# GpSimd's weight-splitting subtractions get a second wait, on VectorE's progress through attention

## The chip, the cores and the metric

The kernel runs on one core of one Trainium2 chip. The metric is the device time of one execution in microseconds; lower is better. The kernel before the change took 1028.33 us (median of three runs, 1024.11 to 1029.22).

## What is computed

The reference is one layer of an audio tower on 8 sequences. Everything is float32.

```python
h = conv(x)                 # stride-2, kernel-2 convolution, plus the mean of the pair, then a layernorm
h = h + attn(layernorm(h))  # 8 x 375 tokens, width 256, 16 heads of 64, causal mask, softmax
h = h + moe(layernorm(h))   # 8 experts, top 1: (a * sigmoid(g)) @ w2 + b2, with a, g = split(x @ w1 + b1)
```

## The kernel before

The program has two phases. Phase one works through the 8 sequences ("batches", b = 0 to 7), 375 tokens each as three tiles of 125 (`TP`, `NT`). Phase two runs the tokens, sorted by expert, through the expert weights in 31 slots of 128 rows.

Matrix products of phase one and two are done in a split form (`mm3`): an operand is kept as a high half, rounded to the format fp32r, and a low half, which is what the rounding lost. So the weights of all experts have to be split too. That is done in the background of phase one: per batch one expert, in 12 chunks of 128x512 (k = 0 to 11). A chunk goes through four hands:

- SyncE's queue (SP) loads it into `raw[:, k % 4, :]` (`load_chunk`, L389 and L394), but only when the chunk four places back has been stored,
- ScalarE copies it to `raw_hi`, rounding (its `split`, L586), two chunks in each of the pairs 0 to 5,
- GpSimd writes `raw - raw_hi` over `raw` (its `split`, L521), this case's twelve subtractions a batch,
- SP stores both halves to HBM (`store_chunk`, L402), where phase two reads them.

SP issues in a fixed order: load k, store k-2, load k+1, store k-1, and so on, so load k+1 stands behind the wait of store k-2.

A batch has 8 "pairs" p = 0 to 7 of heads 2p and 2p+1. The order in which each engine does its part of a pair is written out by hand (`UNITS` and each engine's `emit`):

- TensorE (PE): scores of the pair into PSUM, `values` of the pair before the last, then projection units (q, k, v, conv, output projection, transposes for the norms, router) with the two `transposes` of the previous pair's heads between them. Scores of pair p+1 wait until `probsT` of the previous pair's two heads has been taken by ScalarE and VectorE.
- VectorE (DVE): `mask_max` for both heads (six instructions, L861, that read the scores in PSUM and the mask in SBUF), `aT_lo` (L890), a unit, a copy of transposed probabilities from PSUM (L877), the division of head 2p (`divide`: L867 and three L872, SBUF to SBUF), another unit and copy, the division of head 2p+1. In pair 3 the layernorm's `z` is made (`normalise`, L818, three instructions) right behind the division of head 6, in pair 5 `n1` (L818) right behind the division of head 10. The router's choice (`choose`, L828 to L834) stands at the end of pair 5.
- ScalarE (ACT): `aT_hi` (L586, waits for `values`), the exponentials of head 2p (L630, wait for the three masked tiles), copies out of PSUM (L586), the exponentials of head 2p+1, more copies, the two chunks.
- GpSimd (POOL): in order the twelve chunk subtractions, and between them three small powers (`rstd`, L532, L536, L543), `scale_shift` of the next batch (L344 and L348, wait for `z`), and three indirect DMAs (L558) that write the previous batch's rows.

The semaphore `masked` counts the instructions of `mask_max`, 48 a batch; `probs_ready` counts the divided heads, 16 a batch; `nth(batch, per, k)` is `batch * per + k + 1`. `stand_alone(engine)` adds one to a semaphore that nobody waits for, so that the waits around it stay separate instructions.

Of the kernel before, what the change touches and what calls it, by code (L numbers as in the profile page):

```python
# [29 lines left out]
TP, NT = 125, 3  # L30
LP = L + 1
H, HD = 16, 64
# [47 lines left out]
def tower(nc, xT, conv_w, conv_b, gamma, beta, w_qkv, w_out, router_w, router_b,  # L80
          w1, b1, w2, b2, out):
    ctx = ExitStack()
    with ctx:  # L83
# [23 lines left out]
        def sem(name):  # L107
            return ctx.enter_context(nc.semaphore(name))
# [152 lines left out]
        scores_done, masked = sem("scores_done"), sem("masked")  # L261
        exp_done, rinv_made, probs_ready = sem("exp_done"), sem("rinv_made"), sem("probs_ready")
# [32 lines left out]
        def nth(batch, per, k):  # L295

            return batch * per + (k + 1)
# [18 lines left out]
        def phase_one(engine, emit):  # L316

            emit(-1, (1,))
            emit(0, (0, 1))
            with engine.Fori(1, B - 1) as b:  # L320
                emit(b, (-1, 0, 1))
            emit(B - 1, (-1, 0))
            emit(B, (-1,))
# [17 lines left out]
        def scale_shift(engine, bb):  # L341

            engine.wait_ge(normed, nth(bb, 2, 0))
            engine.tensor_tensor(z[:, :, :], z[:, :, :],  # L344
                                 gam[0:TP, :].unsqueeze(1).to_broadcast([TP, NT, D]), ALU.mult).then_inc(affine, 1)
            engine.wait_ge(affine, nth(bb, 2, 0))
            o = (bb % 2) * (NT * D)
            engine.tensor_tensor(h1[:, bass.ds(o, NT * D)].rearrange("p (t d) -> p t d", t=NT), z[:, :, :],  # L348
                                 bet[0:TP, :].unsqueeze(1).to_broadcast([TP, NT, D]), ALU.add).then_inc(affine, 1)
# [3 lines left out]
        def stand_alone(engine):  # L353


            engine.sem_inc(waits_passed, 1)
# [132 lines left out]
        @block.gpsimd  # L489
        def _(pool):  # L490

            pool.memset(ident[:, :], 0.0).then_inc(pool_const, 1)
            pool.memset(mask[:, :], 0.0).then_inc(pool_const, 1)
            pool.memset(tri[:, :], 1.0).then_inc(pool_const, 1)
            pool.iota(iot[:, 0:NT], pattern=[[TP, NT]], base=0, channel_multiplier=1).then_inc(pool_const, 1)
            pool.iota(iot[:, 8:8 + E], pattern=[[-1, E]], base=E, channel_multiplier=0).then_inc(pool_const, 1)
            pool.iota(iot[:, 16:16 + E], pattern=[[STRIDE, E]], base=0, channel_multiplier=0).then_inc(pool_const, 1)
            pool.iota(iot[:, 32:63], pattern=[[1, 31]], base=0, channel_multiplier=0).then_inc(pool_const, 1)
            pool.wait_ge(pool_const, 7)
            pool.affine_select(out=ident[:, :], in_=ident[:, :], compare_op=ALU.not_equal, fill=1.0,  # L500
                               base=0, pattern=[[-1, 128]], channel_multiplier=1).then_inc(pool_const, 1)

            pool.affine_select(out=mask[:, 2 * TP:], in_=mask[:, 2 * TP:], compare_op=ALU.is_ge, fill=MASKED,
                               base=0, pattern=[[-1, TP]], channel_multiplier=1).then_inc(pool_const, 1)

            pool.affine_select(out=tri[:, :], in_=tri[:, :], compare_op=ALU.is_gt, fill=0.0,
                               base=0, pattern=[[1, 128]], channel_multiplier=-1).then_inc(pool_const, 1)

            def low_half_q(c):

                cols = slice(0, H * HD)
                pool.wait_ge(w_hi_made, 1 + c)
                pool.tensor_tensor(wq_lo[:, c, cols], wq_raw[:, c, cols], wq_hi[:, c, cols].bitcast(F32),
                                   ALU.subtract).then_inc(w_lo_q_made, 1)

            def split(b, ks, rels):

                for k in ks if 0 in rels else ():
                    pool.wait_ge(chunk_hi_made, b * N_CHUNKS + (k + 1))
                    i = k % N_SPLIT  # L520
                    pool.tensor_tensor(raw[:, i, :].bitcast(F32R), raw[:, i, :], raw_hi[:, i, :].bitcast(F32),  # L521
                                       ALU.subtract).then_inc(chunk_lo_made, 1)

            def emit(b, rels):
                first = isinstance(b, int) and b < 0
                if first:
                    low_half_q(0)
                    low_half_q(1)
                split(b, (0, 1, 2), rels)
                if -1 in rels:  # L530
                    pool.wait_ge(veps_out, nth(b - 1, 1, 0))
                    pool.tensor_tensor(rstd[:, 2, :], veps[:, 2, :], halfs[0:TP, :], ALU.pow).then_inc(rstd_out, 1)  # L532
                split(b, (3, 4), rels)
                if 1 in rels:
                    pool.wait_ge(veps_made, nth(b + 1, 2, 0))
                    pool.tensor_tensor(rstd[:, 0, :], veps[:, 0, :], halfs[0:TP, :], ALU.pow).then_inc(rstd_made, 1)  # L536
                split(b, (5, 6), rels)
                if 1 in rels and not first:
                    scale_shift(pool, b + 1)
                split(b, (7, 8), rels)  # L540
                if 1 in rels:
                    pool.wait_ge(veps_made, nth(b + 1, 2, 1))
                    pool.tensor_tensor(rstd[:, 1, :], veps[:, 1, :], halfs[0:TP, :], ALU.pow).then_inc(rstd_made, 1)  # L543
                if first:
                    pool.wait_ge(normed, 2)
                    pool.wait_ge(wo_halved, 1)
                    for c in range(NP):
                        last = pool.tensor_tensor(wo_lo[:, c, :], wo_raw[:, c, :], wo_hi[:, c, :].bitcast(F32),
                                                  ALU.subtract)
                    last.then_inc(wo_halved, 1)  # L550
                split(b, (9, 10, 11), rels)
                if -1 in rels:

                    pool.wait_ge(pads_sent, (E + SPARE) * 16)
                    pool.wait_ge(pos_made, nth(b - 1, 1, 0))
                    stand_alone(pool)
                    for t in range(NT):
                        pool.indirect_dma_start(rows, bass.IndirectOffsetOnAxis(pos[:, t:t + 1], 0),  # L558
                                                rowbuf[:, t, :], None).then_inc(rows_sent, 16)

                if isinstance(b, int) and b == 0:

                    pool.wait_ge(dve_const, 3)
                    for r in [e * STRIDE for e in range(E)] + [E * STRIDE + n * SLOT for n in range(SPARE)]:
                        pool.dma_start(rows[r:r + SLOT, :], pad[:, :]).then_inc(pads_sent, 16)

            phase_one(pool, emit)


            def slot(s, par):  # L570
                pool.wait_ge(y_ready, s + 1)
                stand_alone(pool)
                pool.indirect_dma_start(out, bass.IndirectOffsetOnAxis(ids[:, par:par + 1], 0), yo[:, par, :], None,  # L573
                                        bounds_check=T - 1, oob_is_err=False).then_inc(out_sent[par], 16)

            with pool.Fori(0, N_SLOTS // 2) as i:
                for par in range(2):
                    slot(2 * i + par, par)
            for s in range(N_SLOTS // 2 * 2, N_SLOTS):
                slot(s, s % 2)  # L580
# [833 lines left out]
```

## Time and profile before

| | |
|---|---|
| median of three runs | 1028.33 us |
| the profiled execution: its time | 1024.78 us |
| its span, first to last instruction | 1023.0 us |
| mean granted TensorE clock | 0.974 of full speed |
| GpSimd, 96 chunk subtractions | 125.1 us, mean 1305 ns |
| VectorE, 384 divisions (L872) | 151.4 us, median 345 ns, longest 1974 ns |

The profile names each group of instructions by its line, its engine, what it writes and what it reads. Times are counted from the start of the span. Phase one fills the span up to about 700 us. Its middle batches (1 to 6) repeat with a period of 81.8 us; batch 4 is read here, whose scores begin at 352.74 us. Its pairs begin at 352.74, 363.61, 376.53, 388.20, 397.83, 407.21, 416.41 and 426.47 us.

### The profile page before, as it was taken

Reading aid. Unit: us, or ns where it says so; the run is one execution under the profiler, and the core shown is the slowest. Engines: PE = TensorE matmul, PEld = TensorE weight load, DVE = VectorE, ACT = ScalarE, POOL = GpSimd, SP = SyncE. Lnnn points to the kernel's source line nnn. Section 1 sums busy time; section 2 is a strip of 40 time slices with the busy share of each in tenths; the row PEclk is TensorE's granted clock in tenths of the full one; section 3 lists DMA queues with packets and bytes.
Section 4 is the critical chain, followed back from the end, with each engine's and each line's share of the span. In section 5 each row is a group of like instructions: output and inputs, shape, how many; then the busy total and the mean of one; then the engine's idle time right before and its main releaser. Section 6 shows DMA issues by size and latency. Waiting matters only on the chain. (4 is left out here: it accounts for less than half of the span.)

```text
span 1023.0 us, 23599 instructions
## 1 busy us (share of the span) xinstructions
PE 935.0 (91%) x6482; PEld 790.1 (77%) x6483; DVE 727.2 (71%) x2340; ACT 506.6 (50%) x1497; POOL 255.0 (25%) x228
## 2 busy tenths in 40 slices
PE   4698999999999999999999999972999999999996
PEld 2577887787787787878788778751888888888885
DVE  4678688778678778868768877755566666666674
ACT  3557657647657556756665766720222222222221
POOL 3436134224124224124223422211010110110111
PEclk9899999999999999999999999995999999999998
DMA  7147546235245344443533524457856478882110
GB/s 276 63 148 247 164 124 216 61 125 203 71 128 174 107 143 129 153 124 123 184 93 123 185 84 134 155 201 303 328 196 254 171 288 319 327 300 78 41 34 6
DMA packets 73786, 168.33 MB, mean 165 GB/s; under 512 B 11435, under 2 KB 33714, under 8 KB 70648
## 3 DMA queue, kind: packets, MB, share of 16 engines
q1 hardware_dynamic: 56448, 146.15, 41.0%
q0 software_dynamic: 8064, 13.26, 4.3%
q10 hardware_dynamic: 9208, 8.21, 2.8%
q8 instruction: 21, 0.34, 0.1%
q14 instruction: 45, 0.37, 0.1%
HBM read 104.00 MB, written 64.55 MB: 165 GB/s over the span
## 5 line engine op out<-in xcount | busy, mean ns | idle before, releaser
L630 ACT ACTIVATE probs<-probs,nmax 125x125 f32<-125x125 f32 (+2 forms) x384 | 188.4, 495 | 17.9 <-DVE nmax L861 16.4
L521 POOL TENSOR_TENSOR raw<-raw,raw_hi 128x512 fp32r<-128x512 f32 x96 | 125.1, 1305 | 259.3 <-ACT raw_hi L586 259.1
L872 DVE TENSOR_SCALAR probs<-probs,rinv 125x125 f32<-125x125 f32 (+2 forms) x384 | 151.4, 451 | 7.5 <-issue 3.0
L686 ACT ACTIVATE sg<-gs 128x512 f32<-128x512 f32 x62 | 39.2, 632 | 198.9 <-DVE gs L1080 198.9
L586 ACT ACTIVATE aT_hi<-pv 128x375 fp32r<-128x375 f32 x64 | 31.1, 485 | 182.9 <-PE pv L1272 182.9
L1124 PE MATMUL aux<-nT_hi,wq_hi 128*128 128x376 f32 x256 | 96.1, 375 | 5.6 <-ACT n2T L586 3.8
L573 POOL DMA_INDIRECT out_rows<-yo,ids x31 | 30.3, 976 | 283.2 <-DVE yo L1099 274.4
L1272 PE MATMUL pv<-probsT,vv 125*64 125x375 f32 (+2 forms) x768 | 96.5, 385 | 0.7 <-DVE probsT L877 0.7
L1124 PE MATMUL aux<-ew,actT_hi 128*128 x496 | 95.7, 291 | 0.4 <-DVE ys L1092 0.4
L1272 PEld LDWEIGHTS pv<-probsT,vv 125*64 125x64 f32 x768 | 50.0, 137 | 52.7 <-issue 42.8
L1124 PE MATMUL aux<-nT_hi,wq_lo 128*128 128x376 f32 x256 | 86.2, 337 | 0.0
L1124 PE MATMUL sA<-kk,qq 64*125 64x375 f32 (+1 forms) x256 | 70.6, 396 | 17.1 <-ACT probsT L586 15.9
L1124 PE MATMUL aux<-nT_lo,wq_hi 128*128 128x376 f32 x256 | 85.8, 335 | 0.0
L1124 PE MATMUL aux<-ew,xsT_hi 128*128 x248 | 78.2, 396 | 0.0
L1124 PEld LDWEIGHTS sA<-kk,qq 64*125 64x125 f32 x256 | 42.1, 183 | 44.6 <-issue 15.8
L1124 PEld LDWEIGHTS aux<-ew,actT_hi 128*128 128x128 f32 x496 | 75.5, 189 | 0.7 <-issue 0.7
L630 ACT ACTIVATION_READ_ACCUMULATOR probs<-probs,nmax 125x1 f32 x384 | 73.2, 191 | 0.0
L1124 PE MATMUL sB<-kk,qq 64*125 64x375 f32 (+1 forms) x256 | 71.1, 398 | 0.0
L1124 PE MATMUL aux<-ew,actT_lo 128*128 x248 | 69.4, 280 | 0.0
L861 DVE CUSTOM_DVE_ANT_0 probs<-sA,mask 125x375 f32<-125x375 f32 (+1 forms) x128 | 48.2, 413 | 28.7 <-issue 15.9
L558 POOL DMA_INDIRECT token_rows<-rowbuf,pos x24 | 29.6, 1233 | 136.4 <-issue 136.4
L586 ACT ACTIVATE raw_hi<-raw 128x512 fp32r<-128x512 f32 x96 | 60.4, 629 | 0.0
(214 smaller groups left out, 2611.5 us busy)
## 6 DMA issues: line engine op xcount, KB each, us to landing
raw<-in_w SPq DMA_DIRECT2D x96, 256.0 KB, 3.6
expert_w_hi<-raw_hi SPq DMA_DIRECT2D x96, 256.0 KB, 2.0
expert_w_lo<-raw SPq DMA_DIRECT2D x96, 256.0 KB, 2.4
ew<-expert_w_hi SPq DMA_DIRECT2D x8, 3072.0 KB
ew<-expert_w_lo SPq DMA_DIRECT2D x8, 3072.0 KB
ew<-in_b SPq DMA_DIRECT2D x8, 1024.0 KB
xT_in<-in_xT SPq DMA_DIRECT2D x8, 750.0 KB, 4.9
hs<-token_rows ACTq DMA_DIRECT2D x31, 130.0 KB
```

Of the source, the lines that this page charges most:

```text
L521: pool.tensor_tensor(raw[:, i, :].bitcast(F32R), raw[:, i, :], raw_hi[:, i, :].bitcast(F32), ALU.subtract).then_inc(chunk_lo_made, 1)
L558: pool.indirect_dma_start(rows, bass.IndirectOffsetOnAxis(pos[:, t:t + 1], 0), rowbuf[:, t, :], None).then_inc(rows_sent, 16)
L573: pool.indirect_dma_start(out, bass.IndirectOffsetOnAxis(ids[:, par:par + 1], 0), yo[:, par, :], None, bounds_check=T - 1, oob_is_err=Fals ...
L586: return nc.scalar.activation(dst, src, ACT.Copy)
L630: last = nc.scalar.activation(s, s, ACT.Exp, bias=nmax[:, h % 4, t:t + 1], scale=-1.0, accum_out=rsum[:, h % 4, t:t + 1])
L686: nc.scalar.activation(sg[:, j, :], gs[:, j, :], ACT.Sigmoid).then_inc(gated, 1)
L861: V.tensor_tensor_reduce(out=probs[:, h % 4, o:o + n], in0=bk[0:TP, bo:bo + n], in1=mask[0:TP, L - n:L], scale=-HD ** -0.5, scalar=3e38, o ...
L872: last = V.tensor_scalar(s, s, rinv[:, h % 4, t:t + 1], None, ALU.mult)
L1124: return nc.tensor.matmul(o, l, r, start=start, stop=stop)
L1272: last = nc.tensor.matmul(pv[a * HD:(a + 1) * HD, first:L], vv[:, p // 2 % 2, j, c:c + HD], probsT[:, a, o:o + n], start=(j == 0), stop=(j ...
```

## The change

Every chunk subtraction gets a second wait. A chunk with an even k waits until VectorE has done the first of the six masking instructions of pair k//2+1; one with an odd k waits until VectorE has divided head 2p of that pair, p = k//2+1. So each subtraction is now tied to the pair after the one in which ScalarE rounds the chunk. The order of GpSimd's queue is moved to match: the powers, `scale_shift` and the others stand behind one fewer subtraction than before. `scale_shift` itself stays on GpSimd, and no arithmetic is changed.

```diff
--- before.py
+++ after.py
@@ -517,6 +517,12 @@
 
                 for k in ks if 0 in rels else ():
                     pool.wait_ge(chunk_hi_made, b * N_CHUNKS + (k + 1))
+                    stand_alone(pool)
+                    p = k // 2 + 1
+                    if k % 2 == 0:
+                        pool.wait_ge(masked, nth(b, NT * H, NT * 2 * p))
+                    else:
+                        pool.wait_ge(probs_ready, nth(b, H, 2 * p))
                     i = k % N_SPLIT
                     pool.tensor_tensor(raw[:, i, :].bitcast(F32R), raw[:, i, :], raw_hi[:, i, :].bitcast(F32),
                                        ALU.subtract).then_inc(chunk_lo_made, 1)
@@ -526,18 +532,18 @@
                 if first:
                     low_half_q(0)
                     low_half_q(1)
-                split(b, (0, 1, 2), rels)
+                split(b, (0, 1), rels)
                 if -1 in rels:
                     pool.wait_ge(veps_out, nth(b - 1, 1, 0))
                     pool.tensor_tensor(rstd[:, 2, :], veps[:, 2, :], halfs[0:TP, :], ALU.pow).then_inc(rstd_out, 1)
-                split(b, (3, 4), rels)
+                split(b, (2, 3), rels)
                 if 1 in rels:
                     pool.wait_ge(veps_made, nth(b + 1, 2, 0))
                     pool.tensor_tensor(rstd[:, 0, :], veps[:, 0, :], halfs[0:TP, :], ALU.pow).then_inc(rstd_made, 1)
-                split(b, (5, 6), rels)
+                split(b, (4, 5), rels)
                 if 1 in rels and not first:
                     scale_shift(pool, b + 1)
-                split(b, (7, 8), rels)
+                split(b, (6, 7), rels)
                 if 1 in rels:
                     pool.wait_ge(veps_made, nth(b + 1, 2, 1))
                     pool.tensor_tensor(rstd[:, 1, :], veps[:, 1, :], halfs[0:TP, :], ALU.pow).then_inc(rstd_made, 1)
@@ -548,7 +554,7 @@
                         last = pool.tensor_tensor(wo_lo[:, c, :], wo_raw[:, c, :], wo_hi[:, c, :].bitcast(F32),
                                                   ALU.subtract)
                     last.then_inc(wo_halved, 1)
-                split(b, (9, 10, 11), rels)
+                split(b, (8, 9, 10, 11), rels)
                 if -1 in rels:
 
                     pool.wait_ge(pads_sent, (E + SPARE) * 16)
```

## Rows read from the trace of the kernel before

**Rows 1.** The profile's first part: busy time, share of the span, instructions.

```profile
PE 935.0 (91%) x6482; PEld 790.1 (77%) x6483; DVE 727.2 (71%) x2340; ACT 506.6 (50%) x1497; POOL 255.0 (25%) x228
```

**Rows 2.** Engines' busy time in pairs 4 and 6 of batch 4 (window, length, busy).

```profile
397.83:407.21 9.38, 7.79 (x61) 6.14 (x61) 8.10 (x26) 7.16 (x24) 5.77 (x5) 1.00 0.51 167
416.41:426.47 10.06, 9.12 (x68) 7.22 (x67) 7.95 (x31) 7.05 (x24) 1.85 (x2) 1.00 0.61 197
```

**Rows 3.** TensorE in order of time (start, duration, instructions, idle before, releaser).

```profile
358.09 0.56 PE L1259 MATMUL sA<-ident,probs 125*125 125x125 f32 x3 [1.17 <-DVE nmax L861]
```

**Rows 4.** ScalarE in order of time, batch 4.

```profile
400.83 0.49 ACT L586 ACTIVATE aT_hi<-pv 128x375 fp32r<-128x375 f32 x1 [2.00 <-PE pv L1272]
401.44 0.40 ACT L630 ACTIVATE probs<-probs,nmax 125x125 f32<-125x125 f32 x1
...
415.00 0.62 ACT L586 ACTIVATE raw_hi<-raw 128x512 fp32r<-128x512 f32 x1
...
420.67 0.40 ACT L630 ACTIVATE probs<-probs,nmax 125x125 f32<-125x125 f32 x1 [0.77 <-DVE nmax L861]
```

**Rows 5.** GpSimd in order of time, batch 4.

```profile
386.04 1.48 POOL L521 TENSOR_TENSOR raw<-raw,raw_hi 128x512 fp32r<-128x512 f32 x1 [5.50 <-ACT raw_hi L586]
...
397.08 1.28 POOL L521 TENSOR_TENSOR raw<-raw,raw_hi 128x512 fp32r<-128x512 f32 x1 [4.30 <-ACT raw_hi L586]
398.32 1.86 POOL L344 TENSOR_TENSOR z<-z,gam 125x768 f32<-125x768 f32 x1
400.40 1.85 POOL L348 TENSOR_TENSOR h<-z,bet 125x768 f32 x1 [0.22 <-POOL z L344]
...
415.70 1.28 POOL L521 TENSOR_TENSOR raw<-raw,raw_hi 128x512 fp32r<-128x512 f32 x1 [4.78 <-ACT raw_hi L586]
...
417.49 1.28 POOL L521 TENSOR_TENSOR raw<-raw,raw_hi 128x512 fp32r<-128x512 f32 x1 [0.51 <-ACT raw_hi L586]
```

**Rows 6.** VectorE in pairs 3 and 4 of batch 4, in order of time.

```profile
394.46 0.87 DVE L872 TENSOR_SCALAR probs<-probs,rinv 125x125 f32<-125x125 f32 x3
395.24 1.05 DVE L818 TENSOR_SCALAR z<-u,mv,rstd 125x256 f32<-125x256 f32 x3
396.21 0.54 DVE L877 COPY probsT<-tB 125x375 f32<-125x375 f32 x1
...
396.87 3.52 DVE L872 TENSOR_SCALAR probs<-probs,rinv 125x125 f32<-125x125 f32 x3
400.31 0.53 DVE L861 CUSTOM_DVE_ANT_0 probs<-sA,mask 125x375 f32<-125x375 f32 x1
```

**Rows 7.** VectorE in narrower windows: single divisions, and two back to back.

```profile
397.07 1.44 DVE L872 TENSOR_SCALAR probs<-probs,rinv 125x250 f32<-125x250 f32 x1
...
398.43 1.96 DVE L872 TENSOR_SCALAR probs<-probs,rinv 125x375 f32<-125x375 f32 x1
...
385.72 0.67 DVE L872 TENSOR_SCALAR probs<-probs,rinv 125x250 f32<-125x250 f32 x2
```

**Rows 8.** VectorE in pairs 5 and 6 of batch 4, in order of time.

```profile
414.25 1.05 DVE L818 TENSOR_SCALAR n<-h,mv,rstd 125x256 f32 x3
415.22 0.54 DVE L877 COPY probsT<-tB 125x375 f32<-125x375 f32 x1
...
415.88 1.77 DVE L872 TENSOR_SCALAR probs<-probs,rinv 125x125 f32<-125x125 f32 x3
...
419.53 0.55 DVE L861 CUSTOM_DVE_ANT_0 probs<-sA,mask 125x375 f32<-125x375 f32 x1
```

**Rows 9.** One line's instructions: count, duration in ns minimum/median/maximum, first and last start.

```profile
L829 DVE TENSOR_TENSOR r<-lg,rm x8: 183/832/841, 172.4 to 696.9; 125x24 f32<-125x24 f32 x8
```

**Rows 10.** VectorE in batch 7, where two chunk subtractions meet a normalisation.

```profile
628.81 2.96 DVE L818 TENSOR_SCALAR rowbuf<-rowbuf,mv,rstd 125x256 f32<-125x256 f32 x3
```

**Rows 11.** SP's queue, load of chunk 9 (start, duration), and the profile's DMA issues.

```profile
399.65 0.41 SPq L394 DMA_DIRECT2D raw<-in_w  x1
...
raw<-in_w SPq DMA_DIRECT2D x96, 256.0 KB, 3.6
```

## The prediction

> **What bounds the kernel now.** I read the profile's first part, then the windows of single pairs, then each engine in order of time. TensorE is busy 91% of the span [rows 1], so VectorE time is worth something only where TensorE waits for it. Batch 4 shows where that is. Its eight windows give a busy TensorE for the whole window in pairs 1, 2, 3, 5 and 7. Pair 4 has 9.38 - 7.79 = 1.59 us idle, pair 6 10.06 - 9.12 = 0.94 us [rows 2], pair 0 1.3 us, 1.17 of it in one wait [rows 3]. That is 3.8 us of 81.8 a batch, all there is to win. The other middle batches repeat these numbers; there are six (1 to 6), the first without the idle time of pair 0.
>
> **What the subtractions cost VectorE now.** A division of three instructions takes 0.87 us alone and 3.52 us in pair 3 [rows 6]: its second instruction stands behind a chunk subtraction, 1.44 us, its third behind the scale, 1.96 us [rows 5, 7]. The division of head 11 takes 1.77 us beside the subtraction at 415.70 [rows 5, 8], and the router's first instruction 0.83 us beside that at 417.49, where its shortest case has 0.18 [rows 5, 9]. The normalisation is hit as well: 2.96 us beside two subtractions, 1.05 beside none [rows 6, 10]. The masks are not: the one at 400.31 takes 0.53 us with the shift running beside it from 400.40 [rows 5, 6]. So even chunks, started half a microsecond into 2 us of masks, are free of conflict.
>
> **Odd chunks.** Their trigger is the end of the division of head 2p, and a subtraction lasts 1.28 us. What VectorE does in these 1.28 us decides. In pairs 1, 4 and 6 (chunks 1, 7, 11) it waits for TensorE or ScalarE and reads PSUM: free. In pair 2 (chunk 3) the next division is held about 0.45 us, which the waits of the convolution's units absorb. In pair 3 (chunk 5) `z` follows at once, in pair 5 (chunk 9) `n1`. These two collide in each batch from 0 to 6.
>
> **Pair 3 into pair 4.** The division of head 6 ends at 394.46 + 0.87 = 395.33 [rows 6]. GpSimd starts 0.08 us after a release (415.00 + 0.62 to 415.70) [rows 4, 5], so at 395.41, 0.17 us into the first `z` instruction. A subtraction that meets VectorE at work lasts up to 1.48 us instead of 1.28 [rows 5]; I take 1.37, until 396.78. The second `z` instruction waits for it and ends some 0.15 later, as at 398.51 against 398.36 [rows 5, 7]; the third adds 0.33. So `z` is done at 397.26, not 396.29: 0.97 us late. The bounds are 0 and 1.3 us.
>
> The scale needs `z`: 397.34 to 399.20. It used to start at 398.32, so it now runs ahead of the division of head 7, which asks at 396.87 + 0.97 = 397.84 [rows 6] and waits until 399.20. Its first and second instruction then go, the third asks 0.26 us after the second (the two of 0.67 us are 0.41 and the rest) [rows 7], at 399.47. The shift asks 0.22 us after the scale's end [rows 5], at 399.42, and goes first: at 397.08 a subtraction won against a division of 397.07, at 386.04 another lost by 0.06 [rows 5, 7]. It ends at 401.27, the third instruction 0.21 later (now 400.39 against 400.18) [rows 5, 7], and the masks of pair 4 begin at 401.40, not 400.31 [rows 6]: **1.1 us later**. With the order the other way round they would begin about 399.8.
>
> Pair 4 has no cover. ScalarE's exponentials start at 401.44 [rows 4], right after the third mask, and everything in its queue up to the copy that releases the scores of pair 5 follows without idle time. TensorE already waits for it 1.59 us. Late masks therefore cost their full 1.1 us. Early masks give almost nothing: `aT_hi` ends at 400.83 + 0.49 = 401.32 and stands ahead of the exponentials [rows 4], so at most 0.2 us; I take 0.1.
>
> **Pair 5 into pair 6.** The same collision makes `n1` 0.97 us late, the copy behind it ends at 415.22 + 0.54 + 0.97 = 416.73 [rows 8], and the scores of pair 6, begun at 416.41 [rows 2], wait until 416.78: 0.37 us lost. The division of head 11 loses its stretch (-0.90) and the router's first instruction its own (-0.65), so the masks of pair 6 begin at 419.53 + 0.97 - 0.90 - 0.65 = 418.95, 0.58 us earlier. ScalarE waited 0.77 us for them [rows 4]; with `aT_hi` 0.37 us later it can use about 0.5. The idle 0.94 us shrinks by that: **-0.5 us** at the end of pair 6. Bounds: 0 and -0.94.
>
> **Pair 0** waits for masks that VectorE starts 3 us after its last instruction, at the loop's end; no subtraction is near, and it stays. The subtractions that leave pairs 0 and 1 free divisions there under a TensorE that has no idle time.
>
> **The chunks' supply.** Load k+1 now waits for chunk k-2's later subtraction. A load starts 1.3 us after a subtraction's end (398.36 to 399.65) and lands 3.6 us later [rows 5, 11]. For chunk 7: chunk 4 is done at 392.8, the load lands about 397.7; ScalarE wants it at 398.21 and is idle for 2.00 us behind it [rows 4]. Chunk 9 lands about 408.2 for 408.4. Chunk 5 has 0.8 us, chunk 11 about 1. Behind all of them stands a wait of ScalarE of 2 us or more. Cost 0. The last stores end some 3 us later in batch 7, where SP's next transfer waits for projections that end in the same pair.
>
> **What stands behind the new waits on GpSimd.** The power for the router's norm is behind chunk 1 (done about 373.6, its input comes at 378.3), that for `z` behind chunk 3 (386.2, input at 390.6), that for `n1` behind chunk 7 (about 406.8, input after 408.5), the indirect DMAs behind chunk 11, and they wait for pair 7. Only `scale_shift` has a tight neighbour, chunk 5, and that ends (396.78) before `z` does. No VectorE instruction waits longer for a power.
>
> **Sum.** Six middle batches at 1.1 - 0.5 = 0.6 us: +3.6. Batch 0 has both collisions and less to win in pair 6: +1.2. Batch 7 has no `z`, no `n1` and no scale: only gains, -0.5. Together +4.3 us on the profiled execution, whose span of 1023.0 and time of 1024.78 lie 3.5 us under the median of 1028.33. Against the median: 1032.6.
>
> The Trainium skill (SBUF — State Buffer, A bandwidth-pool intuition that's wrong) says that GpSimd work locked out by VectorE resumes about 115 ns after VectorE's instruction ends. By that figure, an estimate, a shift that asks during the second division would come too late for the place ahead of the third, the sum would be that of rival (1) below, and the time 1024.6. The sum here goes by the rows.
>
> **Rivals.**
> (1) The third division gets in ahead of the shift. For it: the margin is only 0.05 us. Against it: the two starts at 397.07 and 397.08. Masks of pair 4 then start 0.5 us early, worth 0.1: six times (-0.1 - 0.5) = -3.6, batch 0 +0.4, batch 7 -0.5: -3.7, 1024.6.
> (2) No collision at `z` and `n1`, because GpSimd wakes later or the subtraction is held behind them; then all of pair 6's idle time and 0.2 us of pair 4 go, -1.1 us in each of seven batches: -8, 1020. Against it: the normalisation was stretched to 2.96 us [rows 10].
> (3) Slower: the chunks come late to ScalarE. It decides once a load takes over 5.6 us (3.6, and the 2.0 of idle time behind the chunk). Each microsecond beyond delays the exponentials one for one. One such microsecond a batch on top of the sum: +7, so +11, 1040. For it: nearly every load now starts later. Against it: the median of 3.6.
>
> **Numbers.** A change of 0.5% is 5.1 us; less can't be told from none here. Forecast case 0.52, rival (1) 0.20, rival (2) 0.12, rival (3) 0.16. The forecast's +4.3 has its own range of +2 to +7, from the bound on the late `z` and on pair 6; two fifths of it lie beyond 5.1: slower 0.20, same 0.32. Rival (1) is same but for 0.02. Slower 0.36, same 0.51, faster 0.13. The range 1023 to 1038 takes in rival (1), leaves out (2) and the far part of (3).
>
> **What would show it.** In the profile after: even chunks beside masks, all masks at 0.54 us; `z` and `n1` of about 2.0 us for three instructions instead of 1.05; divisions of head 11 at 0.87 us and the router's first instruction at 0.18; the scale before the division of head 7 and the shift between its second and third instruction; pair 4 about 10.4 us long instead of 9.38; pairs 5 and 6 together 0.5 us shorter; pair 1's 12.9 us unchanged. I am wrong if the shift stands behind the division, if pair 4 doesn't grow, or if ScalarE waits for a chunk.

## The result, and the profile after

The changed kernel takes 1032.36 us (median of 17 runs, 1030.12 to 1034.07); the kernel before takes 1024.44 us (median of 17 runs, 1023.11 to 1029.22; the 1028.33 us ahead of the prediction was the median of the first three). The ratio is 1.0066, with a 95% interval of 1.0054 to 1.0079: slower by about 6.8 us. That is the distance of the means; the medians lie 7.9 us apart, and the two profiled executions too, because four of the kernel before's seventeen runs took over 1027 us and lift its mean (beside the experiments its runs of that length had a granted clock of 0.967 to 0.971, most others 0.974). The profiled execution took 1032.64 us with a span of 1030.8 us.

The profile's first part for the changed kernel answers to [rows 1].

```profile
PE 938.2 (91%) x6482; PEld 792.3 (77%) x6483; DVE 717.8 (70%) x2340; ACT 505.9 (49%) x1497; POOL 254.1 (25%) x228
```

VectorE is busy 9.4 us less and the kernel is slower: less work on VectorE gained nothing in total, since the time counts only where TensorE waits. Pairs 4, 5 and 6 of batch 4 (start and end, length, then busy time of PE, PEld, DVE, ACT, POOL, granted clock, DMA share, GB/s) answer to [rows 2].

```profile
404.34:414.71 10.37, 8.03 (x61) 6.21 (x60) 9.09 (x27) 7.16 (x24) 5.67 (x4) 1.00 0.49 168
414.71:424.37 9.66, 9.26 (x73) 7.86 (x73) 7.90 (x31) 6.87 (x23) 3.49 (x3) 1.00 0.45 145
424.37:433.86 9.49, 9.01 (x67) 7.21 (x67) 6.91 (x31) 6.72 (x24) 2.57 (x2) 1.00 0.75 247
```

Pair 4 grew from 9.38 to 10.37 us, pair 5 from 9.20 to 9.66, pair 6 fell from 10.06 to 9.49. Together +0.88 us a batch. The other pairs of batch 4 have their old lengths within 0.05 us; the largest change of another pair in a middle batch is 0.19 us, in pair 0 of batch 3.

VectorE in pairs 3 to 6, in order of time (start, duration, instructions, idle before and releaser); it answers to [rows 6, 8].

```profile
401.72 2.02 DVE L824 TENSOR_SCALAR z<-u,mv,rstd 125x256 f32<-125x256 f32 x3
403.66 0.54 DVE L883 COPY probsT<-tB 125x375 f32<-125x375 f32 x1
...
404.31 3.58 DVE L878 TENSOR_SCALAR probs<-probs,rinv 125x125 f32<-125x125 f32 x3
407.82 0.53 DVE L867 CUSTOM_DVE_ANT_0 probs<-sA,mask 125x375 f32<-125x375 f32 x1
...
421.75 2.01 DVE L824 TENSOR_SCALAR n<-h,mv,rstd 125x256 f32 x3
423.69 0.53 DVE L883 COPY probsT<-tB 125x375 f32<-125x375 f32 x1
...
424.34 0.87 DVE L878 TENSOR_SCALAR probs<-probs,rinv 125x125 f32<-125x125 f32 x3
...
425.55 0.18 DVE L835 TENSOR_TENSOR r<-lg,rm 125x24 f32<-125x24 f32 x1
```

The last two instructions of the division of head 7, from a narrower window, answer to [rows 7]:

```profile
405.64 2.25 DVE L878 TENSOR_SCALAR probs<-probs,rinv 125x250 f32<-125x250 f32 x2
```

GpSimd over the same stretch; it answers to [rows 5].

```profile
401.88 1.38 POOL L527 TENSOR_TENSOR raw<-raw,raw_hi 128x512 fp32r<-128x512 f32 x1 [2.64 <-DVE probs L878]
403.82 1.82 POOL L344 TENSOR_TENSOR z<-z,gam 125x768 f32<-125x768 f32 x1 [0.55 <-DVE z L824]
405.87 1.82 POOL L348 TENSOR_TENSOR h<-z,bet 125x768 f32 x1 [0.23 <-POOL z L344]
...
421.92 1.37 POOL L527 TENSOR_TENSOR raw<-raw,raw_hi 128x512 fp32r<-128x512 f32 x1 [3.50 <-DVE probs L878]
```

Two subtractions meet a normalisation (401.88 `z`, 421.92 `n1`; 2.02 and 2.01 us for three instructions instead of 1.05). The scale holds the first instruction of the division of head 7, until 405.64, and the shift the third; the division takes 3.58 us and the masks of pair 4 begin 407.82 - 404.34 = 3.48 us into the pair, where it was 400.31 - 397.83 = 2.48 [rows 2, 6]. The router's first instruction and the division of head 11 have their short times. TensorE's waits in pairs 4 to 6, and then the start of ScalarE's exponentials in pair 4, which answers to [rows 4]:

```profile
408.96 0.59 PE L1265 MATMUL sA<-ident,probs 125*125 125x125 f32 x3 [0.38 <-DVE nmax L867]
...
410.83 0.44 PE L1130 MATMUL aux<-nT_hi,wq_hi 128*128 128x376 f32 x1 [0.95 <-ACT n2T L592]
...
414.71 0.58 PE L1130 MATMUL sA<-kk,qq 64*125 64x375 f32 x1 [1.01 <-ACT probsT L592]
...
424.37 0.55 PE L1130 MATMUL sA<-kk,qq 64*125 64x375 f32 x1 [0.39 <-DVE probsT L883]
...
433.31 0.43 PE L1214 MATMUL aux<-ident,n 125*128 125x125 f32 x2 [0.36 <-DVE nT_lo L785]
```

```profile
408.94 0.40 ACT L636 ACTIVATE probs<-probs,nmax 125x125 f32<-125x125 f32 x1 [1.11 <-DVE nmax L867]
```

The exponentials start 4.60 us into the pair instead of 3.61, because they wait 1.11 us for the masks. TensorE's first two waits are the late masks, directly (no such wait before) and through ScalarE (0.95 us, 0.58 before); the fourth is the copy behind the late `n1`, and new. The third and the fifth stand in the kernel before as well, at 1.00 and 0.37 us. The even chunks did what the change says: GpSimd waited for the first mask 107.1 us in 27 waits (the other even chunks stood behind something later), and no mask was stretched (384 of them, the widest at most 549 ns).

### The profile page after: what moved, and what is told of

It is laid out like the page before. It is cut to its first block and busy times, and to the rows that moved or that the text cites. A ratio compares the mean times of both kernels' runs of the same rounds, so it can differ in the third digit from the quotient of the medians.

```text
span 1030.8 us, 23767 instructions
## 1 busy us (share of the span) xinstructions
PE 938.2 (91%) x6482; PEld 792.3 (77%) x6483; DVE 717.8 (70%) x2340; ACT 505.9 (49%) x1497; POOL 254.1 (25%) x228
## 5 line engine op out<-in xcount | busy, mean ns | idle before, releaser
L878 DVE TENSOR_SCALAR probs<-probs,rinv 125x125 f32<-125x125 f32 (+2 forms) x384 | 134.9, 409 | 7.4 <-issue 3.0
L1130 PEld LDWEIGHTS aux<-nT_hi,wq_hi 128*128 128x128 f32 x256 | 48.8, 190 | 16.5 <-ACT n2T L592 7.4
```

Source lines behind the costliest of these rows:

```text
L878: last = V.tensor_scalar(s, s, rinv[:, h % 4, t:t + 1], None, ALU.mult)
L1130: return nc.tensor.matmul(o, l, r, start=start, stop=stop)
```

## The experiments

Two theories stood against each other. **A**: the loss comes from the two subtractions that meet `z` and `n1`, and from what follows them, scale and shift before the masks. **B**: it comes from the later chunks and the new order on GpSimd as such. All lengths below are those of batch 4; batches 2 to 6 of each kernel agree with it within 0.03 us in pairs 4 to 6.

**E1, chunks 5 and 9 without the second wait** (the changed kernel, all else kept):

```diff
-                    stand_alone(pool)
                     p = k // 2 + 1
-                    if k % 2 == 0:
-                        pool.wait_ge(masked, nth(b, NT * H, NT * 2 * p))
-                    else:
-                        pool.wait_ge(probs_ready, nth(b, H, 2 * p))
+                    if k not in (5, 9):
+                        stand_alone(pool)
+                        if k % 2 == 0:
+                            pool.wait_ge(masked, nth(b, NT * H, NT * 2 * p))
+                        else:
+                            pool.wait_ge(probs_ready, nth(b, H, 2 * p))
```

> The changed kernel without the second wait for chunks 5 and 9; each then runs right behind the chunk before it, beside masks and PSUM copies. Theory A (the loss comes from the two subtractions that meet z and n1): z and n1 back at 1.05 us for three, pair 5 back at 9.20 us, pair 6 at 9.5, pair 4 about 9.4 to 9.5 since scale and shift still meet the division of head 7; a middle batch of about 81.4 us against 81.85 before and 82.75 in the changed kernel; in all 2 to 3 us under the kernel before. Theory B (the loss comes from the later chunks and the new order on GpSimd as such): a batch stays near 82.7 us and the time near 7 us over the kernel before.

1023.82 us against 1024.33, ratio 0.9986 (0.9971 to 1.0001). Pairs 4 to 6:

```profile
396.27:405.73 9.46, 7.80 (x61) 6.15 (x60) 8.19 (x27) 7.16 (x24) 4.77 (x4) 1.00 0.44 154
405.73:414.93 9.20, 9.20 (x73) 7.84 (x73) 7.44 (x33) 6.51 (x21) 3.37 (x3) 1.00 0.68 213
414.93:424.44 9.51, 9.03 (x67) 7.16 (x67) 6.39 (x30) 7.10 (x24) 2.56 (x2) 1.00 0.60 187
```

Ten of the twelve waits are still there and the loss is gone: B falls. The batch takes 81.34 us, as expected (81.4). The 2 to 3 us in all are not in the medians, which differ by 0.5; the interval, 3.0 us faster to 0.1 slower, reaches to them. The last section comes back to this. Pair 5 is back at 9.20 us and pair 6 stays at 9.51. The wanted effect of the change is in pair 6, 10.06 - 9.51 = 0.55 us a batch; 0.08 us are given back in pair 4, where the division of head 7 still takes 3.61 us.

**E2, the new order on GpSimd without any second wait.**

```diff
                     pool.wait_ge(chunk_hi_made, b * N_CHUNKS + (k + 1))
-                    stand_alone(pool)
-                    p = k // 2 + 1
-                    if k % 2 == 0:
-                        pool.wait_ge(masked, nth(b, NT * H, NT * 2 * p))
-                    else:
-                        pool.wait_ge(probs_ready, nth(b, H, 2 * p))
```

> The changed kernel's order on GpSimd, but none of the second waits. Theory A: the subtractions collide with divisions as before, the scale runs right behind z and ahead of the division of head 7; masks of pair 4 within 0.2 us of the kernel before, batch 81.8 to 82.0 us, time within 2 us of the kernel before. Theory B: order counts, so most of the 0.9 us a batch stays.

1024.78 us against 1024.33, ratio 1.0007 (0.9990 to 1.0023). Pairs 4, 5 and 6 take 9.47, 9.19 and 10.06 us. The order alone costs 0.09 us a batch, in pair 4.

**E3, the kernel before with the second wait for chunk 5 alone.**

```diff
                     pool.wait_ge(chunk_hi_made, b * N_CHUNKS + (k + 1))
+                    if k == 5:
+                        stand_alone(pool)
+                        pool.wait_ge(probs_ready, nth(b, H, 6))
```

> The kernel before with the second wait for chunk 5 alone (on the division of head 6). Theory A: z takes about 2.0 us for three, pair 4 grows to about 10.4 us, pairs 5 and 6 stay at 9.20 and 10.06: a batch of 82.8 us, 6 to 8 us over the kernel before. Theory B: one chunk of twelve moves little, under 2 us.

1030.33 us (4 runs) against 1024.33, ratio 1.0058 (1.0037 to 1.0078). The total came as expected, the middle batches did not: pair 4 takes 9.62 us, not 10.4, pairs 5 and 6 are unchanged at 9.19 and 10.07. In batch 0 alone it takes 10.64. GpSimd, and the last two instructions of the division of head 7:

```profile
399.25 1.39 POOL L524 TENSOR_TENSOR raw<-raw,raw_hi 128x512 fp32r<-128x512 f32 x1 [3.90 <-DVE probs L875]
400.92 1.33 POOL L524 TENSOR_TENSOR raw<-raw,raw_hi 128x512 fp32r<-128x512 f32 x1 [0.29 <-ACT raw_hi L589]
402.20 1.83 POOL L344 TENSOR_TENSOR z<-z,gam 125x768 f32<-125x768 f32 x1
404.26 1.94 POOL L348 TENSOR_TENSOR h<-z,bet 125x768 f32 x1 [0.23 <-POOL z L344]
```

```profile
402.25 2.25 DVE L875 TENSOR_SCALAR probs<-probs,rinv 125x250 f32<-125x250 f32 x2
```

In the old order chunk 6 stands between chunk 5 and the scale. It holds the first division instruction, the scale the second, and the third asks before the shift does: the shift is the one that waits (1.94 us instead of 1.83). So with `z` as late, but the third division ahead of the shift, pair 4 loses 0.24 us and not 0.99: most of the cost hangs on the shift's turn. In batch 0 the shift follows the scale after 0.07 us instead of 0.23 (76.55, and 74.66 + 1.82); there it goes first, and chunk 6, scale and shift all hold the division:

```profile
74.14 4.45 DVE L875 TENSOR_SCALAR probs<-probs,rinv 125x125 f32<-125x125 f32 x3
```

The pairs add up to +3.7 us from the first scores to the last, 1.9 of them in batch 0; the medians say 6.0, and four runs don't settle the rest.

**E4, the shift asks later.** The changed kernel, in `scale_shift`:

```diff
             engine.wait_ge(affine, nth(bb, 2, 0))
+            for _ in range(6):
+                stand_alone(engine)
             o = (bb % 2) * (NT * D)
```

> The changed kernel with six more semaphore increments on GpSimd between scale and shift, which ask for the shift a few tenths of a microsecond later; nothing else moves. If the shift wins its place ahead of the third division instruction by only 0.05 us, it now loses it: the division of head 7 takes about 2.1 us instead of 3.58, pair 4 falls from 10.37 to about 9.4 us, pairs 5 and 6 stay at 9.65 and 9.50, a batch of about 81.8 us. If the late z alone makes the masks late, pair 4 stays at 10.3 to 10.4.

One run, 1024.38 us; the middle pairs tell more than it does. GpSimd's three, and VectorE beside them:

```profile
396.52 1.38 POOL L529 TENSOR_TENSOR raw<-raw,raw_hi 128x512 fp32r<-128x512 f32 x1 [2.63 <-DVE probs L880]
398.45 1.82 POOL L344 TENSOR_TENSOR z<-z,gam 125x768 f32<-125x768 f32 x1 [0.55 <-DVE z L826]
400.99 1.84 POOL L350 TENSOR_TENSOR h<-z,bet 125x768 f32 x1 [0.71 <-POOL z L344]
```

```profile
396.36 2.02 DVE L826 TENSOR_SCALAR z<-u,mv,rstd 125x256 f32<-125x256 f32 x3
...
398.95 1.99 DVE L880 TENSOR_SCALAR probs<-probs,rinv 125x125 f32<-125x125 f32 x3
400.86 0.53 DVE L869 CUSTOM_DVE_ANT_0 probs<-sA,mask 125x375 f32<-125x375 f32 x1
```

The gap between scale and shift grew from 0.23 to 0.71 us, the division of head 7 fell from 3.58 to 1.99, and pair 4 from 10.37 to 9.16 us, with `z` as late as before. A delay of half a microsecond on GpSimd gives back 1.2 us in pair 4 of each middle batch, more than the 0.99 that the change had cost there. Pairs 5 and 6 stay at 9.64 and 9.53 us.

**E5, chunks 5 and 9 free, and scale and shift beside the masks.** E1 and, ahead of `scale_shift(pool, b + 1)`:

```diff
+                    stand_alone(pool)
+                    pool.wait_ge(probs_ready, nth(b, H, 7))
                     scale_shift(pool, b + 1)
```

> As e1, and scale and shift wait until head 7 is divided, so that they run beside the masks of pair 4. Theory A (whatever GpSimd runs in front of a VectorE division that the masks stand behind costs TensorE time, and nothing else does): division of head 7 at 0.87 us, scale and shift in 1.85 us each beside masks, pair 4 at 9.16 us as in e4, pair 5 at 9.20, pair 6 at 9.5, a batch of 81.0 us against 81.85; 5 to 6 us under the kernel before, ratio about 0.9945. If the later shift makes something else late (the statistics of the next batch at the end of pair 4), pair 4 or 5 grows instead.

1022.16 us against 1024.71, ratio 0.9964 (0.9946 to 0.9982): faster than the kernel before, and the lowest median here, though its interval overlaps that of E1. Pairs 4 and 6, and then pair 3 of batch 7 and its first part:

```profile
397.07:406.23 9.16, 7.80 (x61) 6.15 (x60) 5.83 (x24) 7.05 (x24) 6.15 (x4) 1.00 0.44 151
...
415.43:424.94 9.51, 9.03 (x67) 7.17 (x67) 6.39 (x30) 7.11 (x24) 2.55 (x2) 1.00 0.56 186
...
626.23:637.49 11.26, 11.26 (x73) 9.14 (x73) 6.51 (x26) 7.12 (x22) 2.51 (x2) 0.85 0.69 211
...
626.23:629.00 2.77, 2.77 (x14) 1.68 (x15) 1.38 (x6) 0.63 (x1) 0.00 (x0) 0.52 0.90 254
```

A batch takes 81.06 us against 81.85. The six middle batches give 4.6 us, a little less than the expected 5 to 6; the median gives 2.6 us, the interval 1.8 to 5.5. The difference stands in the last two rows and in batch 0. In this execution the granted clock was 0.52, that is nearly all at the lower level of 1.2 GHz, at the start of pair 3 of batch 7, behind a pair in which TensorE had been busy 6.53 of 8.65 us (6.54 of 8.64 in the profiled execution before, where the clock stayed at 1.00). The pair took 11.26 us instead of 9.63. Pair 2 of batch 0 took 13.89 us at 0.83 instead of 13.27 at 0.87. From the first scores to the last this execution is 2.6 us faster than the profiled one before: 4.6 won, 1.6 and 0.4 given back in batches 7 and 0.

**E6 and E7, one of the two waits taken away.** The edit of E1 with `(9,)` and with `(5,)`.

> The changed kernel without the second wait of chunk 9 alone. Theory A: n1 at 1.05 us, pair 5 back from 9.65 to 9.20, pair 6 stays at 9.50, pair 4 stays at 10.37: a batch of 82.3 us. If ScalarE alone bounded pair 6, its length would grow by what pair 5 loses (to about 9.9).

> The changed kernel without the second wait of chunk 5 alone. Theory A: z at 1.05 us, pair 4 from 10.37 to about 9.47 as in e1, pair 5 stays at 9.65 and pair 6 at 9.50: a batch of 81.8 us.

One execution each, 1029.63 and 1026.03 us. E6, pairs 4 to 6:

```profile
400.25:410.62 10.37, 8.06 (x62) 6.24 (x61) 9.09 (x27) 7.17 (x24) 5.65 (x4) 1.00 0.49 168
410.62:419.81 9.19, 9.19 (x72) 7.83 (x73) 7.42 (x33) 6.51 (x21) 3.38 (x3) 1.00 0.65 214
419.81:429.32 9.51, 9.03 (x67) 7.17 (x67) 6.39 (x30) 7.10 (x24) 2.56 (x2) 1.00 0.59 187
```

E7 has 9.47, 9.65 and 9.52 us. The two waits are independent: chunk 5's costs 0.90 us in pair 4, chunk 9's 0.46 us in pair 5. Pair 6 is 9.5 us whether pair 5 lost its 0.46 or not. The whole batches take 82.25 and 81.80 us, as expected (82.3 and 81.8).

**E8, the kernel before with scale and shift late** (E5's edit alone).

> The kernel before, none of the new waits on chunks, but scale and shift wait until head 7 is divided. Theory A: division of head 7 keeps only the stretch by chunk 6 (about 2.0 us instead of 3.52), masks of pair 4 start 1 us earlier, which is worth the 0.2 us that ScalarE can use: pair 4 about 9.16, pair 6 unchanged at 10.06, a batch of 81.6 us, 1 to 2 us under the kernel before.

1024.83 us against 1024.71, ratio 0.9995 (0.9975 to 1.0014); pairs 4, 5 and 6 take 9.16, 9.19 and 10.06 us. The 0.22 us a batch are there in the profile, but the expected 1 to 2 us in all are not in the medians; this execution too had the clock at 0.85 over pair 3 of batch 7, 11.26 us.

## Why the prediction came out as it did

**Right, and shown.** Where TensorE waits, and that only these places count: VectorE lost 9.4 us of busy time for nothing. Even chunks beside masks: no stretch. `z` and `n1` stretched (2.02 and 2.01 us), scale ahead of the division of head 7, shift ahead of its third instruction. Masks of pair 4 were put 1.1 us late and are 1.00 late; pair 4 was put at about 10.4 us and takes 10.37. The margin for the shift was put at 0.05 us. In the trace the second division instruction starts at 405.64, the third would ask 0.26 later, at about 405.90 (an estimate, from [rows 7]), and the shift starts at 405.87. E4 shows that the whole cost of pair 4 hangs on this. The floor of pair 4 with early masks, 0.2 us under the kernel before, is 0.22 (E4, E5, E8). The scores of pair 6 were put 0.37 us late; TensorE waits 0.39.

**The step that failed: the end of pair 6.** It was put 0.5 us earlier in each middle batch. Pairs 5 and 6 together went from 9.20 + 10.06 to 9.66 + 9.49, 0.11 us. The prediction let the late scores delay only `aT_hi`, and took what ScalarE's exponentials win as won for the whole pair. The copy that releases TensorE later on has a second bound that the sum left out. That copy before, and then ScalarE after:

```profile
422.88 0.47 ACT L586 ACTIVATE probsT<-sA 125x375 f32<-125x375 f32 x1
...
427.38 0.48 ACT L592 ACTIVATE aT_hi<-pv 128x375 fp32r<-128x375 f32 x1 [2.46 <-PE pv L1278]
427.75 0.39 ACT L636 ACTIVATE probs<-probs,nmax 125x125 f32<-125x125 f32 x1
...
430.26 0.48 ACT L592 ACTIVATE probsT<-sA 125x375 f32<-125x375 f32 x1 [0.17 <-PE tA L1265]
430.64 0.39 ACT L636 ACTIVATE probs<-probs,nmax 125x125 f32<-125x125 f32 x1
```

The exponentials no longer wait for masks. Counted from the scores of pair 5, the masks begin 12.32 us in before and 11.74 after, 0.58 earlier as forecast. The exponentials start 13.46 us in before and 13.04 after, 0.42 earlier; the forecast said about 0.5, where its own terms give 0.77 - 0.37 = 0.40. But the copy behind them (422.88 before, 430.26 after) now waits for TensorE's transposes, which stand behind the late scores in TensorE's order, and comes only 0.12 earlier. From the copy to the end of the pair it is 3.6 us in both. TensorE delays itself by way of ScalarE, and what pair 5 lost stays lost. E6 shows it: with `n1` on time pair 6 has the same 9.51 us, the copy again stands 5.9 us behind its scores, and the whole 0.46 of pair 5 are won. So the pairs give 0.11 us a batch instead of 0.5: over six batches 2.4 us of the forecast's error.

**Mis-sized terms.** Pair 4 cost 0.99 us instead of 1.1, which over six batches is 0.7 us less than forecast. Batch 7 was to give 0.5 us and gave none: its pairs 4 to 6 have their old lengths within 0.02 us, as the exponentials of its pair 6 followed `aT_hi` without a wait already in the kernel before. Batch 0 was to cost 1.2 us and cost 2.3 (from its first scores to those of batch 1: 72.77 before, 75.08 after). Of these, 0.62 lie in its pair 2:

```profile
51.83:65.72 13.89, 13.89 (x73) 10.59 (x73) 7.89 (x28) 6.64 (x20) 2.55 (x2) 0.83 0.46 147
```

The same pair took 13.27 us before at a granted clock of 0.87, TensorE busy throughout in both. E5 shows 13.89 there too, but E1 with the same ten waits 13.30 and E4 with all twelve 13.27, so the waits alone don't decide it. Why the clock was low for longer in the executions of the changed kernel and of E5 is open. The rest of batch 0 is the two collisions, 1.02 in pair 4 and 0.62 in pair 5, which is bigger than in the other batches.

**The sum.** +4.3 was forecast, about +6.8 measured. From the first scores (36.03 and 37.31) to the last (666.21 and 675.20) the profiled executions differ by 7.7 us: 2.3 in batch 0, 5.4 in the six middle ones, 0 in batch 7. What lies ahead of and behind it cancels (+1.28 and -1.25). Against the +4.3, which was worked out for the profiled execution, that is 3.4 us more: +2.4 from the end of pair 6, -0.7 from pair 4, +1.1 from batch 0, +0.5 from batch 7. That the forecast in microseconds, 1032.6, lies so near the measured 1032.36 is accident: it was counted from a median of three that stood 3.9 us above that of seventeen, and the medians differ by 7.9 us, 3.6 more than forecast. The two errors cancel. The direction was called too cautiously: the likeliest case was put at the edge of no change, and it is slower by more than 0.5%.

**The rivals.** (1), the division ahead of the shift, didn't happen, and E4 made it happen: 0.31 us a batch are won in pairs 4 to 6 instead of the 0.6 that were put there, again for want of the gain in pair 6. (2), no collision, didn't happen either; E1 and E5 take the collisions away: the gain is there, though at 0.5 to 0.8 us a batch rather than 1.1, since pair 6 keeps 0.48 us of idle time and pair 4 1.36. (3), late chunks: the prediction called itself wrong if ScalarE waits for a chunk, and it does, where the kernel before had no such wait: 1.8 us in two waits over the whole kernel, at 53.02 in batch 0 and at 638.43 in batch 7. No loss is seen from them: in E4 the wait in batch 0 is 1.62 us long and the pair takes its 13.27, and the pair in batch 7 takes 9.63 as before.

```profile
ACT raw_hi L592 <- DMA raw<-in_w: 1.8, 2, 1.4
```

The sentence on the Trainium skill (SBUF — State Buffer, A bandwidth-pool intuition that's wrong) would have had the shift too late for its place in the division. In this trace it got the place: the shift began at 405.87, with two division instructions of together 2.25 us displayed from 405.64, of which 0.67 are their own [rows 7]. The measurement decides; the Trainium skill's 115 ns was for descriptor writing, and no run here shows that.

## What to carry to other kernels

A wait that steers work to a quiet moment has to be judged by what the other engine does in the whole length of that work, not at its start: the end of an instruction is a bad trigger when the next one is of a kind that the work stretches, as the normalisations here (2.01 us instead of 1.05), and a good one when it isn't, as the masks. Look next at what the delayed result releases: here a 1 us delay of `z` mattered mainly because it moved the shift in between two instructions ahead of the one late wait of the batch. Price a stall only where TensorE is idle, and follow that idle time in both directions, as TensorE's own delay can come back to it through ScalarE.

## What the runs showed that was not expected

Which of two engines gets its turn is settled instruction by instruction, and a few hundredths of a microsecond decide over 1.2 us: with a gap of 0.23 us between scale and shift the third division instruction waits, with 0.71 us it does not (E4), and with one more subtraction in front it is the shift that waits (E3). This repeats in each middle batch.

And one drop of the granted clock over one pair (11.26 us at 0.85 against 9.63 at 1.00) is worth 1.6 us, as much as several of these edits. It hides their gain: of the executions with a mean granted clock of 0.974 or more, the two of E5 average 1019.2 us and the fifteen of the kernel before beside them 1023.6, 4.4 us apart, near the 4.6 that the pairs say; for E1 it is 1021.6 (four) and 1023.6 (fourteen), 2.0 us. But only 2 of 12 executions of E5 and none of 10 of E8 reached that clock, against 15 of 23 of the kernel before. Whether the edits bring the lower clock about, and so cost part of what they win, no run here settles.
